# Attention with V as the stationary operand, and probabilities divided by GpSimd before they are turned

## The diff under test

V becomes the stationary operand and the turned probabilities move, so that the product comes out with channels on partitions and the turn of the output (`turn_out`) and its scaling (`scale_out`) go. With heads of 16, V is padded with zeros to 32 columns per head, `out_t` becomes 128 x 3 chunks for 96 x 2, and the output weights are laid out to match. The division by the row sums moves ahead of the turn and to GpSimd; in attentions 1 to 3 VectorE makes the sums by a reduction. In attentions 1 to 3 turns lag the scores by two tiles with four `p` buffers, in attention 0 by one tile with two.

```diff
-            VW = D + 1 if heads16 else D
+            VW = 32 if heads16 else 64
+            LAG = 2 if heads16 else 1
+            P_BUFFERS = 4 if heads16 else 2
...
-            TURN_BANKS = (4, 5, 7) if heads16 else (4, 5, 4)
+            TURN_BANKS = (4, 5, 4)
...
                     def _(pool):
                         if heads16:
-                            pool.memset(v_all[:, :, :, :], 1.0).then_inc(ones_set.sem, 1)
+                            pool.memset(v_all[:, :, :, :], 0.0).then_inc(zeros_set.sem, 1)
+                        for t in range(NT):
+                            mine = p[:, t % P_BUFFERS, :, :, :].rearrange("p b s t -> p (b s) t")
+                            pool.wait_ge(recip.sem, recip.at(t + 1))
+                            pool.tensor_tensor(mine, mine,
+                                               bc(rtot[:, t % 2, :, :].rearrange("p b s -> p (b s)").unsqueeze(2),
+                                                  [TW, H, TW]), ALU.mult).then_inc(p_scaled.sem, 1)
...
                         def turn(t):
-                            pe.wait_ge(exped.sem, exped.at(t + 1))
+                            pe.wait_ge(p_scaled.sem, p_scaled.at(t + 1))
                             for g in range(3):
-                                if TURN_BANKS.index(TURN_BANKS[g]) < g:
+                                if g == 2:
                                     pe.wait_ge(p_copied.sem, p_copied.at(3 * t + 1))
-                                for e in range(4 * g, 4 * g + 4):
-                                    last = pe.transpose(ps[:TW, TURN_BANKS[g], e % 4 * TW:(e % 4 + 1) * TW],
-                                                        p[:, t % 2, e // 3, e % 3, :], ident[:TW, :TW])
+                                elif t:
+                                    pe.wait_ge(p_copied.sem, p_copied.at(3 * t))
+                                for head in range(4 * g, 4 * g + 4):
+                                    _, _, b, s = place(head)
+                                    last = pe.transpose(ps[:TW, TURN_BANKS[g], head % 4 * TW:(head % 4 + 1) * TW],
+                                                        p[:, t % P_BUFFERS, b, s, :], ident[:TW, :TW])
                                 last.then_inc(p_turned.sem, 1)
 
                         def attend(t):
-                            if t:
+                            if heads16 and t >= 2:
+                                pe.wait_ge(o_copied.sem, o_copied.at(t - 1))
+                            if not heads16 and t:
                                 pe.wait_ge(o_copied.sem, o_copied.at(t))
-                            for e, head in enumerate(heads_by_place):
-                                if e % 4 == 0:
-                                    pe.wait_ge(p_copied.sem, p_copied.at(3 * t + e // 4 + 1))
-                                half, col = (0, head * VW) if heads16 else (head // 6, head % 6 * VW)
-                                last = pe.matmul(ps[:TW, 6 + half, col:col + VW], pt[:, e // 3, e % 3, :],
-                                                 v_all[:, t, head, :], start=True, stop=True)
+                            for head in range(H):
+                                if head % 4 == 0:
+                                    pe.wait_ge(p_copied.sem, p_copied.at(3 * t + head // 4 + 1))
+                                chunk, r, _, _ = place(head)
+                                bank, col = (6 + t % 2, chunk * TW) if heads16 else (6 + chunk // 3, chunk % 3 * TW)
+                                last = pe.matmul(ps[r:r + VW, bank, col:col + TW], v_all[:, t, head, :], pt[:, head, :],
+                                                 start=True, stop=True, skip_group_check=True)
                             last.then_inc(o_made.sem, 1)
...
-                        scores(0)
+                        for t in range(LAG):
+                            scores(t)
                         for t in range(NT):
-                            if t + 1 < NT:
-                                scores(t + 1)
-                            if t:
-                                turn_out(t - 1)
+                            if t + LAG < NT:
+                                scores(t + LAG)
                             turn(t)
                             attend(t)
-                        turn_out(NT - 1)
...
+                        for t in range(LAG):
+                            exps(t)
                         for t in range(NT):
-                            exps(t)
+                            if t + LAG < NT and heads16:
+                                exps(t + LAG)
                             if t:
                                 copy_out(t - 1)
                             copy_turned(t)
+                            if t + LAG < NT and not heads16:
+                                exps(t + LAG)
                         copy_out(NT - 1)
...
+                        def sum_up(t):
+                            dve.wait_ge(exped.sem, exped.at(t + 1))
+                            dve.tensor_reduce(total[:, t % 2, :, :], p[:, t % P_BUFFERS, :, :, :], AX.X,
+                                              ALU.add).then_inc(summed.sem, 1)
+                            dve.wait_ge(summed.sem, summed.at(t + 1))
+
+                        def invert(t):
+                            if select is not None:
+                                dve.wait_ge(exped.sem, exped.at(t + 1))
+                            if t >= 2:
+                                dve.wait_ge(p_scaled.sem, p_scaled.at(t - 1))
+                            dve.reciprocal(rtot[:, t % 2, :, :], total[:, t % 2, :, :]).then_inc(recip.sem, 1)
+
                         def choose(t):
...
                             last.then_inc(scores_read.sem, 1)
+                            if t:
+                                invert(t - 1)
                             dve.wait_ge(scores_read.sem, scores_read.at(t + 1))
...
                         for t in range(NT):
-                            shift(t) if select is None else choose(t)
-                            if t:
-                                scale_out(t - 1)
-                        scale_out(NT - 1)
+                            if select is None:
+                                shift(t)
+                                if t:
+                                    sum_up(t - 1)
+                                    invert(t - 1)
+                            else:
+                                choose(t)
+                        if select is None:
+                            sum_up(NT - 1)
+                        invert(NT - 1)
...
-                wo = sb(st, "w1o", [CP, KC, C])
+                wo = sb(st, "w1o", [128, 3, C])
...
-                o_t = sb(st, "o1_t", [CP, KC, TP])
+                o_t = sb(st, "o1_t", [128, 3, TP])
...
-        "a1_wo": chunked(i["L1_attn_w_proj"], CP),
+        "a1_wo": chunked(slots(i["L1_attn_w_proj"].T).T, 128),
```

More of the change, by code:

```diff
@@ L205, in attention @@
             INNER = H * D
-            OP = CP if heads16 else 128
-            OC = INNER // OP
-            VW = D + 1 if heads16 else D
+            VW = 32 if heads16 else 64
+            LAG = 2 if heads16 else 1
+            P_BUFFERS = 4 if heads16 else 2
             BC = TP // 3
@@ L219, in place @@
                 return chunk, 64 * g, 2 * g + chunk // 3, chunk % 3
-            heads_by_place = sorted(range(H), key=lambda head: place(head)[2:])
             def even(pair):
@@ L237, in attention @@
                     rot = sb(st, name + "_rot", [128, 2, 2, BC])
-                p = sb(st, name + "_p", [TW, 2, 4, 3, TW])
-                pt = sb(st, name + "_pt", [TW, 4, 3, TW])
+                p = sb(st, name + "_p", [TW, P_BUFFERS, 4, 3, TW])
+                pt = sb(st, name + "_pt", [TW, H, TW])
                 nmax = sb(st, name + "_nmax", [TW, 2, 4, 3])
-                total = sb(st, name + "_total", [TW, 2, H])
-                rtot = sb(st, name + "_rtot", [TW, H])
-                o = sb(st, name + "_o", [TW, INNER])
+                total = sb(st, name + "_total", [TW, 2, 4, 3])
+                rtot = sb(st, name + "_rtot", [TW, 2, 4, 3])
                 if select is not None:
@@ L251, in attention @@
                 even_filled, odd_filled = S("at_even_filled"), S("at_odd_filled")
-                rotated, ones_set, scale_set = S("at_rotated"), S("at_ones_set"), S("at_scale")
+                rotated, zeros_set, scale_set = S("at_rotated"), S("at_zeros_set"), S("at_scale")
                 scored, maxed, scores_read = S("at_scored"), S("at_maxed"), S("at_scores_read")
@@ L255, in attention @@
                 exped, p_turned, p_copied = S("at_exped"), S("at_p_turned"), S("at_p_copied")
-                o_made, recip, o_scaled, o_turned, o_copied = (S("at_o_made"), S("at_recip"), S("at_o_scaled"),
-                                                               S("at_o_turned"), S("at_o_copied"))
```

(68 more changed lines are left out.)

## The program it belongs to

```python
# attention 0
dots = einsum('bhid,bhjd->bhij', q, k) * scale[None, :, None, None]
se = dots.mean(axis=1, keepdims=True)
dots = where(diag, neg_inf, dots)
_, idx = top_k(dots, int(n * 0.75))
dots = where(keep, dots, neg_inf) + se
attn = softmax(dots, axis=-1)
out = einsum('bhij,bhjd->bhid', attn, v)
return out.transpose(0, 2, 1, 3).reshape(b, n, h * dh) @ w_out + b_out
# attentions 1 to 3
p = softmax(q @ k.T * D ** -0.5 (masked), axis=-1)
return (p @ v).reshape(B, N, C) @ w_proj + b_proj
```

## Where the time went without the edit

| | |
|---|---|
| median of 3 runs | 4555.66 us (4555.08 to 4561.25) |
| profiled execution | 4542.08 us, span 4540.3 us |
| TensorE busy, whole span | 4072.8 us (90%) |
| VectorE, ScalarE, GpSimd busy | 76%, 61%, 67% |
| attention 0, VectorE L507 of the 11 tiles | first start 168.8 us, last 295.3 us |
| attention 0, its output projection starts | 318.1 us |
| attention 1, VectorE L488 first, projection starts | 587.4 us, 681.2 us |
| attention 1, projection, 24 matmuls | start 681.2 to 690.6 us |
| attention 3, projection, 32 matmuls | start 1108.1 to 1117.5 us |
| 200 to 250 us (attention 0): TensorE, VectorE, ScalarE busy, clock | 39.94, 42.67, 26.62 of 50 us, 0.74 |
| 600 to 650 us (attention 1): the same | 50.00, 21.61, 19.32 of 50 us, 0.57 |
| one tile of attention 1: first score matmul to the maximum | 656.72 us to 658.55 us |

### One profiled run, no edit

How to read it: one execution, slowest core, us unless ns; L and a number is a source line. 1 busy time by engine, 2 the same in 40 slices (tenths; PEclk the granted TensorE clock), 3 DMA queues, 4 the chain that set the end, 5 groups by cost and what they waited for, 6 DMA issues and landing times. The chain is left out here.

```text
span 4540.3 us, 45998 instructions
## 1 busy us (share of the span) xinstructions
PE 4072.8 (90%) x15412; PEld 2520.2 (56%) x15412; DVE 3450.9 (76%) x3460; ACT 2776.0 (61%) x5175; POOL 3058.0 (67%) x1558
## 2 busy tenths in 40 slices
PE   6889999989879999999999999999999999999978
PEld 3664485768545555555555555555555555555543
DVE  2563332434169999999999999999999999999961
ACT  1341131223367777777777787787777777777730
POOL 1000000000069999999999999999999999999960
PEclk8879969676879999999999999999999999999986
DMA  1001000000032232232232232232232322322300
GB/s 64 1 1 24 8 1 26 1 19 1 10 127 94 90 134 89 90 133 90 92 130 90 97 124 91 102 121 89 107 117 90 112 110 90 118 103 91 118 16 8
DMA packets 51718, 342.63 MB, mean 75 GB/s; under 512 B 19911, under 2 KB 29808, under 8 KB 34908
## 3 DMA queue, kind: packets, MB, share of 16 engines
q1 hardware_dynamic: 51484, 339.69, 20.3%
HBM read 336.42 MB, written 3.24 MB: 75 GB/s over the span
## 5 line engine op out<-in xcount | busy, mean ns | idle before, releaser
L1702 POOL TENSOR_TENSOR m_hid<-m_hid,m_bcs 128x864 f32<-128x864 f32 x1024 | 2039.4, 2023 | 19.5 <-DVE m_hid L1694 19.3
L1694 DVE TENSOR_TENSOR_SCAN m_hid<-ps,m_hid 128x864 f32<-128x864 f32 x1024 | 1943.6, 1939 | 21.8 <-ACT ps L1614 11.8
L1614 ACT ACTIVATE ps<-m_dt,m_a_neg 128x280 f32<-128x280 f32 x3072 | 1344.6, 484 | 562.1 <-DVE m_hid L1694 558.7
L1724 PE MATMUL ps<-m_hid,ident 128*128 128x512 f32 (+1 forms) x4096 | 1613.6, 534 | 47.5 <-POOL m_hid L1702 47.5
L1680 POOL TENSOR_TENSOR m_hid<-m_dtu,m_bcs 128x864 f32<-128x864 f32 x512 | 1029.5, 2022 | 342.5 <-DVE m_dtu L1546 342.5
L1724 PEld LDWEIGHTS ps<-m_hid,ident 128*128 128x128 f32 x4096 | 771.6, 191 | 754.5 <-issue 522.8
L277 POOL MEMSET at_v<- 108x2244 f32 x3 | 5.9, 1967 | 808.4 <-POOLq L121 808.4
L1620 PE MATMUL ps<-m_proj,ident 80*128 80x288 f32 x1024 | 341.0, 436 | 64.1 <-ACT m_dt L1535 28.9
L1620 PEld LDWEIGHTS ps<-m_proj,ident 80*128 80x128 f32 x1024 | 182.8, 197 | 233.3 <-issue 195.0
L1420 PE MATMUL ps<-m_hn,m_w_in 96*128 96x288 f32 (+2 forms) x1024 | 222.7, 372 | 64.7 <-DVE m_hid L1671 59.0
L1671 DVE TENSOR_TENSOR m_hid<-m_dtu,ps 128x864 f32<-128x864 f32 x256 | 264.1, 1032 | 6.4 <-PE ps L1620 6.4
(11 more groups left out here) (258 smaller groups left out, 4534.3 us busy)
## 6 DMA issues: line engine op xcount, KB each, us to landing
m_bcs<-bc_rows SPq DMA_DIRECT2D x128, 2304.0 KB, 11.9
m_w_next<-in_m_w_scan SPq DMA_DIRECT2D x16, 313.5 KB, 5.2
m_w_in<-in_m_w_in SPq DMA_DIRECT2D x16, 288.0 KB, 3.4
m_w_gate<-in_m_w_in SPq DMA_DIRECT2D x16, 288.0 KB, 14.6
patches<-in_patches SPq DMA_DIRECT2D x6, 576.0 KB, 6.4
moe_w<-in_moe_w SPq DMA_DIRECT2D x2, 1296.0 KB, 11.2
f_w<-in_f_w SPq DMA_DIRECT2D x4, 576.0 KB, 4.9
bc_rows<-m_proj SPq DMA_DIRECT2D x64, 36.0 KB, 1.5
```

The lines of the kernel that those rows point to most:

```text
L1614: last = act.activation(d[:, :, 1:], images(dt[:, Q % 2, j, :])[:, :, 1:], ACT.Exp, scale=a_neg[:, j, n:n + 1])
L1694: dve.tensor_tensor_scan(v, wide(DECAY + 2 * (n % 2)), v, 0.0, ALU.mult, ALU.add).then_inc(scanned.sem, 1)
L1702: pool.tensor_tensor(hid[:, n, :, :], hid[:, n, :, :], bc(bcs[:, Q % 2, ST + n:ST + n + 1, :], [128, JC, Q4]), ALU.mult).then_inc(read_out ...
L1724: last = pe.matmul(wide(YB)[:, lo:hi], ident[:, :], v[:, lo:hi], start=False, stop=n == ST - 1, skip_group_check=True)
```

## A guess before measuring

The prediction took loops of waits across engines to bound the attention tiles. Attention 0 +60 us, attentions 1 to 3 +9 and output projections +15 made +84 us, with mamba layers unchanged: 4640 us, range 4595 to 4690, slower 0.93.

## Timing with the edit

Change in run time: +2.5%.

The changed kernel takes 4670.84 us (4665.78 to 4675.56, 4 runs); the kernel before took 4555.37 us in runs on the same chip. The ratio is 1.0248, 95% interval 1.0233 to 1.0263, so some 106 to 120 us more. The profiled execution has a span of 4664.4 us for 4540.3, 124.1 us more; that is over the 115 us between the medians, since the profiled execution of before (4542.08 us) was 13 us shorter than its median.

What follows compares the result with a forecast made beforehand.

Steps and rivals of the forecast that it cites:

- 6.5 us more over nine steps: Attention 0: reciprocal 0.25 us, GpSimd 3.0, turn and attend 3 to 4 enter each step's loop; +60 us with a longer end.
- GpSimd's pass: Division of a tile's 1296 columns, priced from 2023 ns per 864 at 3.0 us; in attentions 1 to 3 it fits inside.
- the loop that ScalarE closes: Attentions 1 to 3: exps(t+2) issues before copy_turned(t), scores(t+3) stands behind attend(t); 8.9 to 9.1 us a tile.
- scores and masks at 1.8 us: First part of the loop in attentions 1 to 3, ahead of max and shift 3.15 us and exponential 1.3 us.
- 9 were forecast: Attentions 1 to 3: first two steps shorter, drain with two GpSimd passes longer; about +3 us each, +9 in all.
- The 8.5 us that it gave a tile of before: Attentions 1 to 3 before the change: TensorE never idle, a tile taking about 8.5 us.
- The output projections: Three chunks for two: 12 more matmuls at 0.41 us for attentions 1 and 2, 16 at 0.3 for attention 3; +15 us.
- The strongest counter-case: Attentions 1 to 3 reach 4.9 to 6 us per tile, 33 tiles giving back 85 us, 4553 us; faster 0.04, same 0.03.

## Review

### Why the prediction was right, and where 31 us of it were missing

The forecast was slower, 4640 us, 84 us more; measured were 4671 us, 115 us more, within the range. The traces differ by 124 us and the medians by 115, as the profiled execution of before was a fast one. The main cause is order, not work. In TensorE's queue, which runs in order, turn and attend stand between the scores of one tile and those of the next, before and after. The change made them wait for work that comes behind the latest scores: in attention 0 for a reciprocal made after VectorE has read these scores, and for GpSimd; in the others for copies that ScalarE makes after the exponential of the latest tile. So the engines take turns. With two changes of order, turns that lag by two tiles in attention 0 (with a third `p` buffer) and the exponential behind the copies in the others, and with every operation of the change kept, the kernel took 4527.9 us (ratio 0.9935 to the kernel before) in place of 4670.8.

- **Attention 0: the loop was right, and two wrong sizes cancelled.** The prediction said that scores(t+2) stands behind turn(t), that behind GpSimd, and that behind a reciprocal which VectorE makes only after the match_replace of tile t+1, for 6.5 us more over nine steps, 60 us with the end. Measured: the tiles take 207.9 us for 149.3, 58.6 us more, nine steps at 6.3 us more. But what the change put into the loop took 8.2 us in the tile of 18.3 us (reciprocal and handover 0.30, GpSimd 3.59, turn and attend 4.33), 1.7 more than the 6.5 forecast. Against it, scores and masks took 3.44 us up to the first VectorE operation on them, where a tile of before needed 4.91 (238.15 to 243.06 us); the prediction had no change for this part. That the sum came out is in part luck, and the size itself rests on one trace each: with the edit in the other attentions alone, attention 0 took 216.4 us. With turns lagging by two tiles in attention 0 alone, the tiles took 146.1 us and the kernel 76 us less.
- **Its terms.** GpSimd's pass was put at 3.0 us; it took 3.54 there and 2.35 us in the other attentions, and 2.35 us too in the last pass of attention 0, which has no two-input operation of VectorE beside it. By the row of a multiplication of 864 columns (2023 ns) 2.35 is less than estimated. The difference of 1.19 us is VectorE's: its two-input operation starts 0.16 us earlier and ends at 243.46 us, and 243.46 plus the 2.35 us of an undisturbed pass is 245.81, near the end at 245.67. With GpSimd multiplying the block of one head alone it is the same 1.18 us (1.55 for 0.37), and the kernel took 22 us less in one run. The Trainium skill, "SBUF — State Buffer", section "SBUF: two separate sides", says that GpSimd and a VectorE operation with two SBUF inputs share a pair of ports as an exclusive lock, so that the later of the two waits for the whole instruction. The trace agrees: GpSimd's pass starts 0.16 us behind VectorE's and is 1.19 us longer.
- **Attentions 1 to 3: the loop was right, its length was mis-sized.** The prediction named the loop that ScalarE closes by issuing the exponential of tile t+2 before the copies of tile t, and gave it 8.9 to 9.1 us. It took 10.1. The step that failed is scores and masks at 1.8 us: that was the time of a tile in which TensorE ran at full clock. In the new loop the granted clock is 0.50 throughout, the lower of the two levels, and they take 2.73 us. The rest is 0.2 us in copies and attend. Eight such steps in each of three attentions make 26 us. Moved behind the copies, the exponential was out of the loop at the same clock: 6.9 us a tile.
- **The base was misread.** The prediction took attention 1 (93.8 us) for all three; attentions 2 and 3 took 90.9 and 88.1 us before. That is another 9 us. The three together are 48.8 us longer, where 9 were forecast; some 5 us of the difference stay unplaced. The 8.5 us that it gave a tile of before are 93.8 divided by eleven, with the drain in them: the ten steps averaged 7.8, 7.5 and 7.2 us, a mixture of 6.4 us (clock 0.77) and 9.3 us (clock 0.50). The drain, from the last maximum to the projection, did not get longer either: 16.3 us before, 14.6 to 15.8 after. So a part of the loss is clock: at 0.50 a tile went from 9.3 to 10.1 us only, and before, four to six of the ten steps took 6.4. Why TensorE never got the higher clock in the closed loop stays open, as with the loop open it was at 0.50 in attention 2 too. With the exponential moved behind the copies the three took 81.4, 83.0 and 82.2 us for 107.2, 107.8 and 106.6, and the kernel 79 us less.
- **The output projections: too high.** 15 us were forecast for the third chunk; first to last matmul start, the three projections grew by 1.9, 4.4 and 2.1 us, 8.4 in all. Attention 1's ran nearer to full clock than before (36 matmuls in 11.3 us, the longest 534 ns, where 24 had taken 9.4, the longest 923 ns).
- **Not foreseen: 9.1 us in the expert layer behind attention 0.** It has no edit. In the first 20 us of its matmuls the granted clock was 0.50 for 0.83, and a block of eight matmuls took 5.43 us for 2.74 to 2.82. In the three traces with a short attention 0 (the kernel before, and the two whose turns lag by two tiles there) the stretch from its projection to the queries of attention 1 took 234.5 to 235.9 us, in the three with a long one 242.9 to 245.0. That the longer waits of TensorE in attention 0 cause it was not tried apart from them.
- **The strongest counter-case did not come.** It was that the loop through ScalarE is looser than read, and attentions 1 to 3 go at 6 us a tile. They went at 10.1. Its price was off: by the prediction's own terms, 60 and 15 us more and 85 less, it ends at 4546 us and not at 4553. With the loop opened by order they go at 6.9.
- **What the change gives by itself.** Attend in attention 1 takes 1.31 us for 24 matmuls at half clock, where the kernel before needed 4.38 at half clock and 2.37 to 2.57 in its faster tiles. The Trainium skill, "TensorE: Matmul & The Clock Gate", section "Part 3: Packing small matmuls — row/col tiling", says that matmuls in different 32-column tiles of the array run side by side; V of 32 columns at four output partitions is such a case, and the trace fits it. At half clock, with 108 columns moving each time, 12 matmuls of the turn took 2.61 us, 24 of attend with 64 columns of V 2.43 us, and 24 with 32 columns 1.31 us: 218, 101 and 55 ns each, though one lasts 388 ns. Loads of the stationary operand get shorter too (32 columns for 108), and no run separates the two.

### What to carry to other kernels

When work moves ahead of an instruction in an in-order queue, write down for each engine the order of its queue and follow one tile around: if the scores of tile t+k come behind anything that needs the latest scores, the lag does not open the loop, as in attentions 1 to 3, whose tiles took 10.1 us with a lag of two and four buffers. Price such a loop with the durations at both levels of TensorE's clock, and look at which level each tile of the trace ran: here the kernel before had both, and the loop ran at 0.50 throughout. And before an idea is given up as slower, sum the busy times: in the two stretches of the attentions read here no engine was busy for more than 31.3 of 50 us, and another order of the same operations brought the kernel below the one before.

### What the runs showed of the hardware that was not expected

- A GpSimd multiplication of 108 x 1296 with a broadcast second operand takes 2.35 us alone and 3.54 us when a two-input VectorE operation on SBUF of 1.49 us starts 0.16 us before it; one of 108 x 108 takes 0.37 us, and 1.55 us when that operation starts 0.17 us before it. VectorE's operation keeps its 1.49 us.
- TensorE's granted clock stayed at 0.50 through 65 us of attention 1 (680 to 745 us) in which it was busy for 42 us. With the exponential behind the copies it was no higher in attention 2, with TensorE busy for 37.3 of 40 us (0.50 from 930 to 970 us), and 0.63 in attention 1 with TensorE busy for 33.1 of 40 (680 to 720 us). The tile fell to 6.9 us in both. In the kernel before it was 0.50 from 624.2 to 652.2 us, three tiles of 9.3 us, with TensorE busy for all 27.9 us.
